# Attention steps in pairs: scores and values of two steps in one run, sums at the next group's head, all maxima placed by ScalarE

### What does this kernel compute?

```python
x = x + rotated(x)                                     # folded into one 256 x 256 matrix, "rot"
y = x + _attention(_tc_rmsnorm(x, t, g1...), Wq, Wk, Wv, Wo)
out = x + y + _swiglu(_tc_rmsnorm(y, t, g2...), gate_w, hid_w, out_w)

def _attention(x, Wq, Wk, Wv, Wo):
    q, k, v = (x @ Wq.T), (x @ Wk.T), (x @ Wv.T)       # each as (B, L, 16 heads, 16)
    attn = jnp.einsum('blhd,bmhd->bhlm', q, k) / scale
    p = jax.nn.softmax(attn, axis=-1)
    o = jnp.einsum('bhlm,bmhd->blhd', p, v).reshape(B, L, D)
    return o @ Wo.T
```

### Which lines change?

On TensorE the steps of the first three groups are written out: the scores of steps 2 and 3, 4 and 5, 6 and 7 (and 0 and 1 of the next group) are issued together, and so are the values of steps 2 and 3, 4 and 5, 6 and 7; ring items stand between. The previous group's sum moves from step 2 to step 0 (the scale from 5 to 3), with three unread matmuls there instead of four, and those in the first two steps are gone. The turn comes three steps after the last maximum instead of two; step 3 takes four maxima and step 20 none. ScalarE places both halves of the turned maxima for groups 1 to 3. On GpSimd the order of jobs is changed.

```diff
@@ -40,7 +40,7 @@
 PROBS = 8
 WARM_TURNS = (2, 0, 0, 0)
 WARM_LOAD = 4
-BUSY_STEP, BUSY_TURN, BUSY_GROUP, BUSY_LAST_START, BUSY_LAST_GROUP = 1, 4, 4, 2, 5
+BUSY_TURN, BUSY_GROUP, BUSY_LAST_START, BUSY_LAST_GROUP = 4, 3, 2, 5
 WARM_NORM = 6
 
 
@@ -149,11 +149,11 @@
         def max_items(g):
             return [("max", g, half, u) for half in range(HALVES) for u in range(UNITS)]
 
-        FILLED_STEPS = 2
-        TURN_LAG = 2
+        TURN_LAG = 3
         LEAD, LEAD_TURN = 4, 2
-        SUM_STEP = 2
+        SUM_STEP = 0
         SCALE_LAG = 3
+        MORE_MAXIMA, NO_MAXIMA = 3, 20
 
         LAST_SUM_STEP = 0
         LAST_SCALE_LAG = 2
@@ -165,12 +165,13 @@
             if s in turn_at:
                 step_items[s].append(("turn", turn_at[s]))
 
-            for item in later[taken:taken + 2]:
+            count = {MORE_MAXIMA: 4, NO_MAXIMA: 0}.get(s, 2)
+            for item in later[taken:taken + count]:
                 step_items[s].append(item)
                 if item == max_items(item[1])[-1]:
                     turn_at[min(s + TURN_LAG, NT * item[1] - 1)] = item[1]
-            taken += 2
-            if NT < s < FULL and s % NT == SUM_STEP:
+            taken += count
+            if NT <= s < FULL and s % NT == SUM_STEP:
                 step_items[s].append(("sum", s // NT - 1))
             if NT < s < FULL and s % NT == SUM_STEP + SCALE_LAG:
                 step_items[s].append(("scale", s // NT - 1))
@@ -517,16 +518,16 @@
 
             split_maxima(1)
             spread_recips(0)
+            scale_outputs(0)
             split_maxima(2)
-            scale_outputs(0)
+            spread_recips(1)
             high_rows(0)
+            scale_outputs(1)
+            split_maxima(3)
             low_rows(0)
-            spread_recips(1)
             high_rows(1)
-            split_maxima(3)
-            scale_outputs(1)
+            spread_recips(2)
             low_rows(1)
-            spread_recips(2)
             scale_outputs(2)
             for t in range(OT):
                 inverse_root(PARTS + t, slice(NT + t, NT + t + 1))
@@ -604,9 +605,10 @@
             def place_maxima(g):
 
                 wait_ring_filled(act, ("turn", g))
-                src = ring_bank(("turn", g))[max_rows(0), :].rearrange("r (p t) -> r p t", p=GP)
-                nc.scalar.activation(q_st[max_rows(0), GP * g:GP * (g + 1), :], src, ACT.Copy
-                                     ).then_inc(ring_free(("turn", g)), 1)
+                for e in range(1 if g == 0 else 2):
+                    src = ring_bank(("turn", g))[max_rows(e), :].rearrange("r (p t) -> r p t", p=GP)
+                    last = nc.scalar.activation(q_st[max_rows(e), GP * g:GP * (g + 1), :], src, ACT.Copy)
+                last.then_inc(ring_free(("turn", g)), 1)
 
             for p in range(2):
                 square_tokens(p)
@@ -828,11 +830,11 @@
                 nc.vector.tensor_reduce(out=half_max[:, g % 2, u // 2, u % 2, half:half + 1], in_=ring_bank(item),
                                         axis=AX.X, op=ALU.max).then_inc(ring_free(item), 1)
 
-            def place_upper(g):
-
-                wait_ring_filled(dve, ("turn", g))
-                src = ring_bank(("turn", g))[max_rows(1), :].rearrange("r (p t) -> r p t", p=GP)
-                nc.vector.tensor_copy(q_st[max_rows(1), GP * g:GP * (g + 1), :], src).then_inc(upper_placed, 1)
+            def place_upper():
+
+                wait_ring_filled(dve, ("turn", 0))
+                src = ring_bank(("turn", 0))[max_rows(1), :].rearrange("r (p t) -> r p t", p=GP)
+                nc.vector.tensor_copy(q_st[max_rows(1), 0:GP, :], src).then_inc(upper_placed, 1)
 
             def join_maxima(g):
 
@@ -856,8 +858,8 @@
                         maximum(item)
                         if item == max_items(item[1])[-1]:
                             join_maxima(item[1])
-                    elif item[0] == "turn":
-                        place_upper(item[1])
+                    elif item == ("turn", 0):
+                        place_upper()
                     elif item[0] == "sum":
                         invert_sums(item[1])
 
@@ -1101,7 +1103,7 @@
                 g = s // NT
                 if s % NT == 0:
                     wait_ring_used(pe, ("turn", g))
-                    pe.wait_ge(upper_placed, g + 1)
+                    pe.wait_ge(upper_placed, 1)
                 if s < FULL:
                     blocks = [(i, s % NT, slice(0, OWN)) for i in range(GP)]
                 else:
@@ -1207,34 +1209,57 @@
             pe.wait_ge(spread_loaded, 16)
             for item in firsts:
                 fill_ring(item)
-            for s in range(CLOSING + 1):
-                if s == FULL:
-                    pe.wait_ge(probs_ready, 2 * (FULL - 1))
-                    busy_rows(2 * s, 0, BUSY_LAST_START)
-                if s and s - 2 not in TURNS:
-                    scores(s)
-                if s - 1 in TURNS:
-                    scores(s + 1)
-                if s in TURNS:
-                    values(s - 1)
+
+            def fill_items(s):
                 for item in step_items[s]:
                     fill_ring(item)
-                    if s < FILLED_STEPS:
-                        if s:
-                            pe.wait_ge(probs_ready, 2 * s)
-                        busy_rows(2 * (s + 1), 1 - item[3] % 2, BUSY_STEP)
-                if s and s % NT == 0:
-                    pe.wait_ge(o_copied, s // NT)
-                    busy(O_BANK, BUSY_GROUP if s < FULL else BUSY_LAST_GROUP)
-                if s in TURNS:
-                    values(s)
-                elif 0 < s < FULL:
-                    if s == 1:
-                        wait_evacuated(pe, *last_user[7])
-                    if s - 1 not in TURNS:
-                        values(s - 1)
-                elif s > FULL:
-                    last_values(s - 1)
+
+            for g in range(LAST):
+                b = NT * g
+                if g:
+                    scores(b)
+                scores(b + 1)
+                fill_items(b)
+                if g:
+                    pe.wait_ge(o_copied, g)
+                    busy(O_BANK, BUSY_GROUP)
+                fill_items(b + 1)
+                if g == 0:
+                    wait_evacuated(pe, *last_user[7])
+                values(b)
+                scores(b + 2)
+                scores(b + 3)
+                fill_items(b + 2)
+                values(b + 1)
+                fill_items(b + 3)
+                scores(b + 4)
+                scores(b + 5)
+                fill_items(b + 4)
+                values(b + 2)
+                values(b + 3)
+                fill_items(b + 5)
+                scores(b + 6)
+                scores(b + 7)
+                fill_items(b + 6)
+                values(b + 4)
+                values(b + 5)
+                fill_items(b + 7)
+                values(b + 6)
+                values(b + 7)
+
+            pe.wait_ge(probs_ready, 2 * (FULL - 1))
+            busy_rows(2 * FULL, 0, BUSY_LAST_START)
+            scores(FULL)
+            scores(FULL + 1)
+            fill_items(FULL)
+            pe.wait_ge(o_copied, LAST)
+            busy(O_BANK, BUSY_LAST_GROUP)
+            fill_items(FULL + 1)
+            last_values(FULL)
+            for s in range(FULL + 2, CLOSING + 1):
+                scores(s)
+                fill_items(s)
+                last_values(s - 1)
 
             def feed(n):
```

### What does the profiler show before the change?

One profiled execution on the slowest core, in us unless ns is written; L12 is line 12 of the kernel. 1 busy time (PEld: TensorE's weight loads), 2 busy tenths in 40 slices (PEclk: granted clock), 3 DMA queues, 4 the chain that ended last, 5 costly groups with the idle time before them and its releaser, 6 DMA issues.

```text
span 119.8 us, 2683 instructions; the slowest of 8 cores (118.4 to 119.8 us)
## 1 busy us (share of the span) xinstructions
PE 111.6 (93%) x987; PEld 80.7 (67%) x987; DVE 75.5 (63%) x168; ACT 69.6 (58%) x162; POOL 44.9 (37%) x55
## 2 busy tenths in 40 slices
PE   4987898899999999999999999999999999999991
PEld 4966786574656874546544555438777889999990
DVE  0551969696939879997988698920022347664541
ACT  2107088652364266888767776888696745544430
POOL 7306625267044390010021999789350300400000
PEclk9999999999999999999999999999999999999999
DMA  0927381744266564563998000000000000000101
GB/s 12 240 88 291 71 315 31 261 107 95 44 105 104 100 109 82 99 105 81 353 295 366 14 0 0 0 0 8 0 8 0 0 0 5 0 0 0 49 3 44
DMA packets 4677, 10.45 MB, mean 87 GB/s; under 512 B 1160, under 2 KB 2912, under 8 KB 4536
## 3 DMA queue, kind: packets, MB, share of 16 engines
q1 hardware_dynamic: 4088, 9.32, 29.9%
q10 hardware_dynamic: 576, 0.95, 2.5%
HBM read 6.74 MB, written 1.05 MB: 65 GB/s over the span
## 4 chain that ended last, share of the span: by engine, by line
PE 64%; DVE 18%; DMA 9%; ACT 3%; issue 2%; POOL 1%; SPq 1%; ACTq 0%; DVEq 0%; POOLq 0%
PE psum L959 15%; PE psum L1249 12%; DVE half_max L828 11%; DMA x_t<-in_xt 9%; PE psum L1116 8%; PE psum L1131 7%; PE psum L1074 6%; PE psum L1149 4%; PE psum L996 3%; PE psum L1081 2%; DVE xn_hi L788 2%; PE psum L1089 1%; PE psum L1004 1%; ACT xf L575 1%; DVE q_st L835 1%
## 5 line engine op out<-in xcount | busy, mean ns | idle before, releaser
L828 DVE TENSOR_REDUCE half_max<-psum 128x1 f32<-128x512 f32 x64 | 40.5, 685 | 5.8 <-PE psum L1074 5.3
L682 ACT ACTIVATE prob<-psum 128x512 f32<-128x512 f32 x64 | 34.2, 598 | 9.1 <-PE psum L1116 8.4
L1116 PEld LDWEIGHTS psum<-q_st,k_st 50*128 50x128 f32 x160 | 11.3, 185 | 9.8 <-ACT prob L682 7.4
L1249 PE MATMUL psum<-yn,f_rows 128*128 128x128 f32 x128 | 17.0, 276 | 0.0
L1116 PE MATMUL psum<-q_st,k_st 50*128 50x256 f32 (+1 forms) x160 | 16.5, 307 | 0.0
L1074 PE MATMUL psum<-k_st,q_st 50*128 50x512 f32 x64 | 16.1, 447 | 0.4 <-ACT k_st L600 0.2
L1249 PEld LDWEIGHTS psum<-yn,f_rows 128*128 128x128 f32 x128 | 15.6, 191 | 0.2 <-issue 0.2
L1131 PE MATMUL psum<-prob,v_sb 128*32 128x256 f32 x192 | 15.3, 391 | 0.2 <-ACT prob L682 0.2
L434 POOL TENSOR_TENSOR inv_rms<-ms_eps,neg_half 128x2 f32<-128x2 f32 (+1 forms) x6 | 4.3, 723 | 16.7 <-ACT ms_eps L552 16.7
L1074 PEld LDWEIGHTS psum<-k_st,q_st 50*128 50x128 f32 x64 | 7.3, 184 | 4.5 <-issue 3.1
L996 PE MATMUL psum<-rot,x_t 128*128 128x256 f32 x32 | 7.6, 385 | 1.6 <-DMA x_t<-in_xt 1.1
(11 more groups left out here) (133 smaller groups left out, 208.2 us busy)
## 6 DMA issues: line engine op xcount, KB each, us to landing
f_rows<-in_ft SPq DMA_DIRECT2D x1, 3072.0 KB, 13.7
k_st<-k_hi SPq DMA_DIRECT2D x24, 64.0 KB, 2.3
w_raw<-in_wt SPq DMA_DIRECT2D x3, 256.0 KB, 7.3
k_st<-k_lo SPq DMA_DIRECT2D x12, 64.0 KB, 2.4
q_st<-scr_q SPq DMA_DIRECT2D x2, 288.0 KB, 4.6
x_t<-in_xt ACTq DMA_DIRECT2D x1, 512.0 KB, 5.3
x_t<-in_xt SPq DMA_DIRECT2D x1, 512.0 KB, 10.2
wo_raw<-in_wot SPq DMA_DIRECT2D x1, 512.0 KB, 4.4
```

The costliest lines, as they stand in the source:

```text
L682: nc.scalar.activation(prob[:, unit % PROBS, :], score_bank(unit), ACT.Exp, scale=DH ** -0.5).then_inc(probs_ready, 1)
L828: nc.vector.tensor_reduce(out=half_max[:, g % 2, u // 2, u % 2, half:half + 1], in_=ring_bank(item), axis=AX.X, op=ALU.max).then_inc(ring_ ...
L1116: last = nc.tensor.matmul(score_bank(unit)[:, n * width:(n + 1) * width], k_st[half_rows(e), p, kt * P:(kt + 1) * P], q_st[half_rows(e), p ...
L1249: last = nc.tensor.matmul(ffn_bank(n)[:, w, :], gate_hid[:, w, kt, tile(ht)], yn[:, t, kt, :], start=kt == 0, stop=kt == KT - 1)
```

### How long did it take before?

| | before |
|---|---|
| median of 3 runs, us | 121.33 (121.2 to 132.6) |
| the profiled execution's own time, us | 121.71 |
| its span on the slowest core, us | 119.8 |
| granted TensorE clock, mean of each core | 0.997 to 1.000 |
| PE busy | 111.6 us (93%) |
| DVE busy | 75.5 us (63%) |
| ACT busy | 69.6 us (58%) |
| POOL busy | 44.9 us (37%) |
| chain that ended last | PE 64%, DVE 18%, DMA 9%, ACT 3% |

### What was predicted before the run?

No one engine was taken to bound the kernel alone; TensorE, VectorE and ScalarE were close. From 121.3 us, gains of 3.2 (three groups) and some 0.3 (unread matmuls), less about 1.0 for new waits, gave 118.8 us, range 117.2 to 121.2.

### What happened to the run time?

The kernel now needs 2.0% more time.

The changed kernel takes 124.07 us (median; 123.31 to 126.51), against 121.48 us for the kernel before on the same chip. The ratio is 1.020, with an interval of 1.0135 to 1.0265: slower, clearly outside noise; whether by more or less than 2% the interval leaves open. Two executions in which several cores stood at a lower granted clock (126.51 us of the changed kernel, 132.6 us of the kernel before) are left out of the ratio. The profiled execution took 124.08 us.

The account below looks back on a forecast made before the run.

Parts of the forecast that it names:

- TensorE saves by longer runs: TensorE's attention steps: fewer turns between scores and values save 0.19 us per paired scores, about 0.14 more for values.
- The forecast of 1.0 us a group: TensorE, per group: runs of values go from eight to five, three times 0.33 us saved.
- neither forbids a group of 11.8 us: VectorE's floor of 10.5 us and ScalarE's load near 11 us a group both allow a group of 11.8 us.
- VectorE's load (10.5 us) as a floor: VectorE, per group: without its placing, its floor falls from about 11.2 to 10.5 us.
- the 0.69 us of placing taken off VectorE: Per group: VectorE loses its placing of 0.69 us; ScalarE takes it on with some 0.6 us.
- The 1.0 us set aside for new waits: About 1.0 us off: paired scores wait for exponentials, and both ScalarE placings (1.2 us) must end before the next group's scores.
- The stated way to the slower side, 122.6 us: Every pair waits for four exponentials and the placing in series, 0.4 us over twelve pairs, 4.8 us; 0.08 chance of slower.
- the balance of maxima matters: VectorE needs 1.24 us a step whatever TensorE saves, so the balance of maxima matters; no separate gain or loss given.
- the 8% for slower: Whole kernel: chance 0.08 of slower, beside 0.47 for faster by over 2% and 0.45 for within 2%.
- eight reductions in 5.01 us: VectorE, per step: two maxima need about 1.24 us, since eight take 5.01 us.
- three groups at 1.1 us: Total gain of three groups, put at 3.2 us: each saves 1.0 us on values and about 0.1 on an unread matmul.

### Why was the prediction wrong?

The forecast was 118.8 us, faster; the kernel took 124.07 us, 2% slower than before.

**The main cause.** The change as a whole (four maxima in one step, the sum at a group's head, longer runs between) delivers the maxima to VectorE less evenly, and what TensorE saves comes back as waits for ring banks that VectorE has not yet emptied. VectorE has about 10.5 us of reductions and small work in a group of heads. Before, it had nothing to do for 1.65 us of the 12.84 us of the second group, and 0.69 us went into placing; in the changed kernel it has nothing to do for 2.54 us of 13.08. The proof is a pair of runs in which every reduction read only half of its keys (0.42 us on average instead of 0.69): the kernel before then took 119.91 us and the changed one 119.46, so the loss of 2.6 us is gone. Halving shortened the first three groups of the changed kernel by 1.22, 1.36 and 1.27 us, and those of the kernel before only by 0.07, 0.62 and 0.55. So VectorE's full load holds up the changed kernel far more than the one before.

**Where the 2.39 us went**, from the first turn to the last group's first sum on undisturbed cores: 0.24 us ahead of the first values, 1.51 in the first group, 0.24 in the second, 0.14 gained in the third, 0.54 in the closing part (the last group's first scores to its first sum). By parts of the change:

- The paired order, with the unread matmuls of the first two steps gone, costs 0.42 us; the kernel with these alone took 121.81 us against 121.76. It gains 0.52 in the second and third group and loses 0.24 before the first values, 0.44 in the first group and 0.26 in the closing part. The two were not tried apart.
- Four maxima in step 3 cost 1.07 us in the first group. The second and third group return 0.12 and 0.58 of it, since the last maxima before the turn are done earlier there: with two maxima in every step the turns wait 0.15 and 0.95 us for GpSimd, with four in step 3 not at all and 0.44. So 0.37 is left.
- GpSimd's new order costs 0.30 in the closing part: TensorE waits 0.49 us there for the spread sums, and 0.19 with the order of before.
- ScalarE's placing costs and gains nothing: undone, all stages were equal within 0.01 us.
- The remaining 1.30 us, 0.45 in the second and 0.87 in the third group, goes with the sum's place and one unread matmul fewer. In the third group much of it is a wait for GpSimd at the turn: with two maxima in every step it is 0.95 us, where the paired order alone has 0.39.

The last item is a remainder and takes for granted that the parts add. That the sum's place is costly is shown in one direction: put at step 0 in the kernel with the paired order alone it cost 1.70 us, 0.45 of it in the second group. In the third group it cost 1.27 us, and most of that is GpSimd's timing: a wait of 0.89 us for GpSimd at the scale, which the changed kernel does not have, and a wait of 0.67 instead of 0.39 us at the turn. Its exact share inside the changed kernel was not isolated, as undoing it there held up two turns by 1.05 and 2.38 us.

**Why the head is a bad place for the sum.** It takes one of three ring banks and half a microsecond of TensorE just where VectorE is ready for the next maxima. With the paired order alone VectorE reduced four in a row near the head and then waited 0.27 us; with the sum put there it reduced two, waited for nothing, reduced two more and then waited 0.52 us, and 0.47 again later. At step 2 TensorE has to wait for ring banks anyway, so the sum is nearly free there; that last reason is read from the timelines and no run isolates it.

**Step by step.** That TensorE saves by longer runs held: two steps of values take 1.00 us from start to next start, where 0.57 twice was 1.14, and eight matmuls of scores 0.74 busy where four took 0.50. The Trainium skill, "TensorEngine Tiling (Array Packing)", Key Properties, says that changing the tiling mode drains TensorE. The 0.14 us agrees with a cost at each change, as scores are tiled by rows and values by columns. The forecast of 1.0 us a group was about half as much again as the second and third group gave on average even with VectorE halved (0.50 and 0.86).

The step that failed was "neither forbids a group of 11.8 us", said of VectorE and ScalarE. The second and third group took 13.08 and 12.53 us; with the reductions halved they took 11.72 and 11.26, so it was VectorE's reductions that forbade it. The forecast took VectorE's load (10.5 us) as a floor to which a group can shrink, as if its idle time could be used up; in a ring of three banks, supplied only between other work, the idle time grew instead, from 1.65 to 2.54 us in the second group. For the same reason the 0.69 us of placing taken off VectorE was worth nothing: VectorE had stood idle for 0.64 us just ahead of it. The Trainium skill, "TensorEngine Tiling (Array Packing)", PSUM Bottleneck, warns that after a 4x speedup by tiling the PSUM copy may become the bottleneck. This case agrees in kind: the 64 reductions read from PSUM, and they took up what a faster order of TensorE had saved.

The 1.0 us set aside for new waits named the wrong ones, paired scores waiting for exponentials and two placings in series. The stated way to the slower side, 122.6 us, rested on the same two. Between the first turn and the last group TensorE's weight loads waited 1.5 us for exponentials, where they had waited 9.1. What grew were their waits for the banks of the maxima, from 0.4 to 3.9 us, and the busy time of the maxima's matmuls, from 16.1 to 19.8 us on a core whose clock stayed up. Such waits partly run beside other work, so they do not add up to the loss. The sentence that the balance of maxima matters was right and stood in no term of the sum. The range (117.2 to 121.2) and the 8% for slower came from treating an engine that was busy 11.2 of 12.84 us as slack. The four maxima in step 3, 1.07 us in the first group, and the 0.54 us of the closing part stood in no term either. Two small slips change nothing: eight reductions in 5.01 us make 1.25 us for two, not 1.24, and three groups at 1.1 us give 3.3, not 3.2.

The clock was not in the forecast. In two of the three executions compared, one or two cores spent some time at 1.2 GHz; in the profiled one this took 3 us and cost the core 1.2 us. The execution without took 123.31 us. So I estimate from this one execution (124.07 less 123.31) that about 0.8 us of the 2.6 is clock.

### What carries over to other kernels?

When two engines pass work through a small ring, compare the consumer's load plus its idle time with the period, not its load alone: saving time on the producer can gain nothing if the consumer is then supplied less evenly. Before moving a small job, look at what its present place hides; here a sum at the head of a group starved the consumer, while a copy taken off the consumer had been free. And judge parts of a bundled change by stage lengths on each core, which here agree to 0.05 us where the whole time scatters by one.

### What did the runs show of the hardware?

TensorE's granted clock fell to its lower level, 1.2 GHz, on some cores and not on others with the same timeline. In the changed kernel it fell on one core of eight behind the burst of four maxima, with TensorE busy 1.70 of the 2 us ahead; the other seven kept 1.00. In the kernel with unpaired order one core stayed low for about 13 us and lost 5.4 us in its second group (18.67 instead of 13.31). Where TensorE stood still for 2.38 us it fell on six cores of eight. With the paired order alone, where no step has more than two maxima, none of ten executions had a core under 0.99. The burst is not the only occasion: with two maxima in every step of the changed kernel one execution of four had a core at 0.986. Which wait brings the clock down was not isolated. But some short waits of TensorE cost more than their length, in some executions, and the slowest of eight cores collects them.
